# A GRU solved by sweeps: the update gate's kept value goes into PSUM by ScalarE instead of by two matmuls

## The chip, the cores and the metric

The kernel runs on the 8 cores of one Trainium2 chip. Four cores each hold one row of the batch, the other four run the same program on zeros. The metric is the device time of the slowest core in microseconds. The kernel before took 269.7, 271.07 and 271.11 us in three runs (median 271.07).

## The reference, cut to what matters

The part that the change touches is a GRU over 512 time steps and 512 channels, on top of a small attention and a layernorm that are not touched:

```python
def cell(h, x):
    gi = x @ W_ih + b_ih
    gh = h @ W_hh + b_hh
    i_r, i_z, i_n = jnp.split(gi, 3, axis=-1)
    h_r, h_z, h_n = jnp.split(gh, 3, axis=-1)
    r = jax.nn.sigmoid(i_r + h_r)
    z = jax.nn.sigmoid(i_z + h_z)
    n = jnp.tanh(i_n + r * h_n)
    h_new = (1.0 - z) * n + z * h
    return (h_new, h_new)
...
_, hs = jax.lax.scan(cell, initial_state, xs)
...
x = x + _L0_cond_ref(x, 1, ...)      # attention over 8 blocks, projection, layernorm
x = x + _L1_cond_ref(cond_2048, x, W_ih, W_hh, b_ih, b_hh)
```

## The kernel before, in words

The recurrence is not run step by step. The kernel guesses all states, computes the gates of all steps from the guess with matmuls, and solves `h = z * h_before + (1 - z) * n` over time with one scan instruction of VectorE. It repeats this in 12 sweeps: one input sweep, five coarse ones (float16 weights and states), one middle one that computes the products of its states almost exactly and keeps them, four fine ones and a final one. In the fine and final sweeps the matmuls only multiply the small change of the states since the middle sweep (tile `d16`) and add the kept products.

A sweep has 8 items: 2 halves of the time axis (256 steps) by 4 chunks of 128 channels, in the order of the table `ORDER`. Item numbers run from 0 to 95: 0-7 input, 8-47 coarse, 48-55 middle, 56-87 fine, 88-95 final. An item uses the newest state of each chunk of its half that is at least `BEHIND = 3` items old (`renewed`, L197), and takes the chunks oldest first (L777).

What one fine item does, engine by engine:

- TensorE (`products`, L716) puts the reset and candidate products in the two halves of one PSUM bank (three banks `p_rn` in turn) and the update product in another (five banks `p_z`). It first adds the kept value of each gate by identity matmuls, one for the float16 high part (L773) and one for the low part (L775), 6 in all; then 12 matmuls with the weights (L783), three for each chunk of states. It waits for `d_ready` before each chunk.
- ScalarE takes the reset gate (L387), the update gate in two forms, 1 - z and z (L399, L400), and tanh (L409).
- VectorE multiplies the candidate product by the reset gate (L585), adds the input part (L598), both in place in PSUM, and runs the scan (L620).
- GpSimd makes the scan's addend (L307) and the change of the states (`change`, L317).

A middle item has 24 matmuls (L751, L753). VectorE adds the input parts to the reset and update products in the tile `grz` (L564, L566), ScalarE makes gates from them and stores high parts: the candidate's (L383), and reset and update together (L402). VectorE makes the gated product into a tile of SBUF (L582), then the candidate's low part (L587); GpSimd makes the low parts of reset and update in one instruction of 512 elements (L299).

Every engine runs its instructions in order. That order is written by `steps` (L230): each step of an item has a lag for coarse, middle, fine/final and input items, and an instruction stands at the place "item number + lag". The engines meet by semaphores that count items.

At the end (L634, L806 to L826) the kernel counts the steps whose state no longer moves; only if some still do, it enters a repetition in float32 (L817 on).

## Time and profile before

| | |
|---|---|
| three runs | 269.7, 271.07, 271.11 us |
| the profiled execution | 269.56 us, span 267.9 us on its slowest core |
| spans of the 8 cores | 263.4 to 267.9 us |
| TensorE busy | 245.3 us, 92% of the span |
| VectorE busy | 196.2 us, 73% |
| ScalarE busy | 160.0 us, 60% |
| GpSimd busy | 122.6 us, 46% |
| input sweep and all ahead of it | until 83 us |
| coarse sweeps | 83 to 147 us on TensorE |
| middle sweep | 147 to 170 us |
| fine and final sweeps | 170 to 254 us |

The page names engines PE (TensorE matmul), PEld (its weight load), DVE (VectorE), ACT (ScalarE), POOL (GpSimd). A matmul's end is modelled, so matmuls overlap in the rows; the distance from one start to the next is what one costs. The same holds for the other engines: an instruction can start before the one ahead of it has ended. A releaser in brackets names what ended an idle time.

### The profile page before, as it was taken

What the parts mean: (1) busy time and instruction counts of PE and PEld (TensorE: products, weight loads), DVE (VectorE), ACT (ScalarE), POOL (GpSimd) and SP (SyncE); (2) the same over time, 40 slices, a digit from 0 to 9 for tenths busy, and PEclk for the clock granted to TensorE, in tenths of its full rate; (3) what the DMA queues carried; (4) which work ended last, traced back from release to release, by engine and by line L of the source; (5) the groups of instructions that cost most, each with busy time, mean ns of one, the idle gap of its engine ahead of it and who ended that gap; (6) DMA issues with size and microseconds to landing.
All of it is one profiled execution on the core that took longest, in us unless ns stands there. A gap on an engine that the chain in (4) does not pass through costs nothing.

```text
span 267.9 us, 5487 instructions; the slowest of 8 cores (263.4 to 267.9 us)
## 1 busy us (share of the span) xinstructions
PE 245.3 (92%) x1889; PEld 206.6 (77%) x1889; DVE 196.2 (73%) x416; ACT 160.0 (60%) x460; POOL 122.6 (46%) x174
## 2 busy tenths in 40 slices
PE   8795969999999999999997999689999999999970
PEld 6534558888888888888885887468888888888860
DVE  0117495346676999999999789978777777777981
ACT  1022022464887877878877476666666666668940
POOL 1006100221323454454444257788767667677950
PEclk9679797999999999999999999979999999999995
DMA  7899950000000000000000000000000000000021
GB/s 197 184 263 300 342 207 6 0 0 0 4 0 0 0 2 2 4 2 0 0 2 1 2 1 2 0 0 2 2 2 0 4 0 2 0 4 0 2 89 74
DMA packets 4142, 11.44 MB, mean 43 GB/s; under 512 B 768, under 2 KB 768, under 8 KB 4112
## 3 DMA queue, kind: packets, MB, share of 16 engines
q1 hardware_dynamic: 3072, 9.96, 12.1%
q10 hardware_dynamic: 1040, 1.10, 1.8%
q8 instruction: 16, 0.26, 0.4%
q14 instruction: 14, 0.11, 0.1%
HBM read 10.01 MB, written 1.05 MB: 41 GB/s over the span
## 4 chain that ended last, share of the span: by engine, by line
PE 67%; DVE 11%; issue 4%; ACT 2%; DVEq 0%; POOL 0%; ACTq 0%; POOLq 0%
PE p_rn L783 24%; PE p_z L783 12%; PE p_rn L747 11%; PE p_z L747 5%; PE p_rn L773 3%; PE p_rn L775 3%; PE p_z L775 2%; PE p_z L773 2%; DVE h L620 1%; PE p_rn L765 1%; PE p_z L765 1%; ACT wih_sb L383 1%; DVE wo_sb L582 1%; DVE p_rn L598 1%; DVE y L566 1%
## 5 line engine op out<-in xcount | busy, mean ns | idle before, releaser
L307 POOL TENSOR_TENSOR add<-wo_sb,x_sb 128x256 f32<-128x256 f32 x96 | 69.7, 726 | 80.7 <-ACT x_sb L409 61.3
L783 PE MATMUL p_rn<-d,whh 128*128 128x256 f16 x320 | 55.9, 276 | 3.1 <-POOL d L317 3.1
L783 PE MATMUL p_rn<-h,whh 128*128 128x256 f16 x320 | 54.8, 273 | 0.0
L409 ACT ACTIVATE x_sb<-p_rn 128x256 f32<-128x256 f32 x96 | 36.6, 382 | 26.4 <-DVE p_rn L598 21.7
L783 PE MATMUL p_z<-d,whh 128*128 128x256 f16 x160 | 44.1, 276 | 0.0
L783 PE MATMUL p_z<-h,whh 128*128 128x256 f16 x160 | 43.6, 272 | 0.0
L387 ACT ACTIVATE wk_sb<-p_rn 128x256 f32<-128x256 f32 x80 | 30.6, 383 | 20.0 <-PE p_rn L783 19.6
L783 PEld LDWEIGHTS p_rn<-d,whh 128*128 128x128 f16 x320 | 31.3, 99 | 8.0 <-POOL d L317 3.8
L598 DVE TENSOR_TENSOR p_rn<-p_rn,gi 128x256 f32<-128x256 f32 x80 | 34.5, 431 | 2.5
L620 DVE TENSOR_TENSOR_SCAN h<-p_z,h,add 128x256 f16<-128x256 f32 x48 | 35.8, 746 | 0.1
L783 PEld LDWEIGHTS p_rn<-h,whh 128*128 128x128 f16 x320 | 31.0, 98 | 4.2 <-DVE h L620 0.3
L400 ACT ACTIVATE p_z<-p_z 128x256 f32<-128x256 f32 x80 | 31.8, 398 | 0.0
L747 PE MATMUL p_rn<-x1T,wih_sb 128*128 128x256 f32 x128 | 30.7, 396 | 0.7 <-ACT x1T L362 0.7
L399 ACT ACTIVATE wo_sb<-p_z 128x256 f32<-128x256 f32 x80 | 30.7, 384 | 0.0
L620 DVE TENSOR_TENSOR_SCAN h_cur<-p_z,h_cur,add 128x256 f32<-128x256 f32 x40 | 29.6, 741 | 1.1 <-POOL add L307 1.0
L747 PEld LDWEIGHTS p_rn<-x1T,wih_sb 128*128 128x128 f32 x128 | 25.3, 199 | 4.6 <-ACT x1T L362 0.9
L585 DVE TENSOR_TENSOR p_rn<-p_rn,wk_sb 128x256 f32<-128x256 f32 x40 | 17.3, 432 | 14.3 <-ACT wk_sb L387 13.8
L317 POOL TENSOR_TENSOR d<-h_cur,h 128x256 f16<-128x256 f32 x40 | 26.9, 673 | 1.0 <-DVE h_cur L620 1.0
L773 PE MATMUL p_rn<-wih_sb,ident 128*128 128x256 f16 x80 | 20.0, 276 | 0.7 <-ACT x_sb L409 0.7
L673 PE MATMUL p_rn<-blank 128*128 128x256 f16 x141 | 19.2, 300 | 1.1 <-DVE blank L456 1.1
L291 POOL CAST gi_sb<-gi 128x512 f16<-128x512 f32 x8 | 4.9, 609 | 33.1 <-DVE gi L557 33.1
L775 PE MATMUL p_rn<-wih_sb,ident 128*128 128x256 f16 x80 | 20.0, 276 | 0.0
(139 smaller groups left out, 425.4 us busy)
## 6 DMA issues: line engine op xcount, KB each, us to landing
wih_sb<-w_ih SPq DMA_DIRECT2D x4, 768.0 KB, 22.6
whh_sb<-w_hh SPq DMA_DIRECT2D x4, 768.0 KB, 27.9
wk_sb<-wkT SPq DMA_DIRECT2D x1, 1024.0 KB, 11.0
wo_sb<-woT SPq DMA_DIRECT2D x1, 1024.0 KB, 20.4
out<-xb SPq DMA_DIRECT2D x4, 256.0 KB, 2.1
x_sb<-x ACTq DMA_DIRECT2D x2, 256.0 KB, 4.5
x_sb<-x SPq DMA_DIRECT2D x2, 256.0 KB, 4.3
beta_b<-ln_b ACTq DMA_DIRECT2D x1, 256.0 KB, 13.4
```

The costliest lines, as they stand in the source:

```text
L307: pool.tensor_tensor(add[:, i % SLOTS, :], zc[:, i % SLOTS, :], nt[:, i % SLOTS, :], ALU.mult).then_inc(add_ready, 1)
L317: pool.tensor_tensor(d16[(i // ITEMS + 1) % 2][:, chunk(i), cols], states_out(i)[:, chunk(i), cols], at_mid[:, chunk(i), cols], ALU.subtra ...
L387: act.activation(rs[:, i % SLOTS, :], products_r(i), ACT.Sigmoid).then_inc(r_ready, 1)
L399: act.activation(zc[:, i % SLOTS, :], pre, ACT.Sigmoid, scale=-1.0)
L400: act.activation(update(i), pre, ACT.Sigmoid).then_inc(z_ready, 1)
L409: act.activation(nt[:, i % SLOTS, :], products_n(i), ACT.Tanh).then_inc(n_ready, 1)
L598: dve.tensor_tensor(products_n(i), gated, gi[:, chunk(i), GATE_N, seg(i)], ALU.add).then_inc(npre_ready, 1)
L620: dve.tensor_tensor_scan(states[:, chunk(i), s.start + 1:s.stop + 1], update(i), add[:, i % SLOTS, :], states[:, chunk(i), s.start:s.start ...
L747: last = pe.matmul(places[g], wih_sb[:, h, columns(g)], x1T[:, h, s], start=(h == 0 and g != GATE_N), stop=(h == C - 1), skip_group_check= ...
L773: pe.matmul(places[g], ident16[:], base_high[:, c, g, s], start=(g != GATE_N), stop=False, skip_group_check=True)
L775: pe.matmul(places[g], ident16[:], base_low[:, c, g, s], start=False, stop=False, skip_group_check=True)
L783: last = pe.matmul(places[g], whh16[:, h, columns(g)], states_of(i, h)[:, h, s], start=False, stop=(n == C - 1), skip_group_check=True)
```

## The change

1. The kept value of the update gate stays one float32 number in SBUF (`base_z`, in the third of `wih_sb` that is free by then). The middle sweep's VectorE writes it there (L566 before, L577 after). In fine and final items ScalarE copies it into the item's `p_z` bank (`seed`, L408 on, the copy is L414), and TensorE's matmuls add onto it: of the 6 identity matmuls the two for the update gate go. The wait for the bank to be free moves from TensorE to the copy, and TensorE waits for `seeded` after its four identity matmuls.
2. ScalarE's high part and GpSimd's low part in the middle sweep cover the reset gate alone (256 elements instead of 512).
3. In the middle sweep VectorE makes the candidate's low part first (L593), then the gated product in place in PSUM (L597), as in the other sweeps, and the argument (L606) reads it there.
4. The lags of `steps` are changed on ScalarE, VectorE and GpSimd, in middle, fine and final items mostly.
5. The repetition works on 4 chunks of 512 steps instead of 8 items of 256.

```diff
-        base16 = wih_sb[:].bitcast(F16).rearrange("p c (m g t) -> p m c g t", m=2, g=GATES)
+        base16 = wih_sb[:, :, 0:2 * T].bitcast(F16).rearrange("p c (m g t) -> p m c g t", m=2, g=2)
         base_high, base_low = base16[:, 0], base16[:, 1]
+        base_z = wih_sb[:, :, 2 * T:3 * T]
+        KEPT = {GATE_R: 0, GATE_N: 1}
...
-                        pool.tensor_tensor(base_low[:, c, 0:2, s], grz[:, i % SLOTS], base_high[:, c, 0:2, s],
+                        pool.tensor_tensor(base_low[:, c, 0, s], grz[:, i % SLOTS, GATE_R, :], base_high[:, c, 0, s],
                                            ALU.subtract).then_inc(base_low_ready, 1)
...
-                        pre = gi[:, chunk(i), GATE_Z, seg(i)] if kind(i) == INPUT else grz[:, i % SLOTS, GATE_Z, :]
+                        pre = gi[:, chunk(i), GATE_Z, seg(i)] if kind(i) == INPUT else base_z[:, chunk(i), seg(i)]
...
-                        act.activation(base_high[:, chunk(i), 0:2, seg(i)], grz[:, i % SLOTS], ACT.Copy
+                        act.activation(base_high[:, chunk(i), 0, seg(i)], grz[:, i % SLOTS, GATE_R, :], ACT.Copy
                                        ).then_inc(base_high_ready, 1)
+
+                def seed(i):
+
+                    if kind(i) in (FINE, FINAL):
+                        act.wait_ge(h_ready, i - Z_BANKS + 1)
+                        if SWEEPS[i // ITEMS - 1] == MID:
+                            act.wait_ge(grz_ready, i + 1 - (N_COARSE + 1) * ITEMS)
+                        act.copy(update(i), base_z[:, chunk(i), seg(i)]).then_inc(seeded, 1)
...
-                for i, step in steps((1, 1.2, 1, 1.3), (1.6, 1.2, 1.4, 1.3), (2.2, 1.95, 1.95, 2.2),
-                                    (2.4, 2.15, 2.95, 2.9), (4.2, 4.3, 4.3, 3.85)):
-                    (reset_gate, update_gate, tanh, far, squared)[step](i)
+                for i, step in steps((1, 1.3, 1.2, 1.3), (1.6, 1.8, 1.75, 1.3), (2.2, 2.65, 1.95, 2.2),
+                                    (2.4, 1.85, 5.3, 2.9), (4.2, 4.55, 4.3, 3.85), (0, -0.45, -0.2, 0)):
+                    (reset_gate, update_gate, tanh, far, squared, seed)[step](i)
...
-                        dve.tensor_tensor(grz[:, i % SLOTS, GATE_Z, :], update(i), gi[:, c, GATE_Z, s], ALU.add
+                        dve.tensor_tensor(base_z[:, c, s], update(i), gi[:, c, GATE_Z, s], ALU.add
                                           ).then_inc(grz_ready, 1)
...
                     elif kind(i) in (COARSE, MID):
-                        gated = products_n(i) if kind(i) == COARSE else rhn[:, i % SLOTS, :]
-                        dve.scalar_tensor_tensor(out=gated, in0=products_n(i), scalar=b_n, in1=r,
+                        if kind(i) == MID:
+                            dve.scalar_tensor_tensor(out=base_low[:, c, 1, s], in0=products_n(i), scalar=b_n,
+                                                     in1=base_high[:, c, 1, s], op0=ALU.add, op1=ALU.subtract
+                                                     ).then_inc(rest_ready, 1)
+                            dve.wait_ge(rest_ready, i % ITEMS + 1)
+                        dve.scalar_tensor_tensor(out=products_n(i), in0=products_n(i), scalar=b_n, in1=r,
                                                  op0=ALU.add, op1=ALU.mult).then_inc(rhn_ready, 1)
                     else:
                         dve.tensor_tensor(products_n(i), products_n(i), r, ALU.mult).then_inc(rhn_ready, 1)
-                    if kind(i) == MID:
-                        dve.scalar_tensor_tensor(out=base_low[:, c, GATE_N, s], in0=products_n(i), scalar=b_n,
-                                                 in1=base_high[:, c, GATE_N, s], op0=ALU.add, op1=ALU.subtract
-                                                 ).then_inc(rest_ready, 1)
...
-                    if i >= Z_BANKS:
+                    if i >= Z_BANKS and kind(i) not in (FINE, FINAL):
 
                         pe.wait_ge(h_ready, i - Z_BANKS + 1)
...
-                        for g in (GATE_R, GATE_N, GATE_Z):
-                            pe.matmul(places[g], ident16[:], base_high[:, c, g, s], start=(g != GATE_N), stop=False,
+                        for g in (GATE_R, GATE_N):
+                            pe.matmul(places[g], ident16[:], base_high[:, c, KEPT[g], s], start=(g != GATE_N),
+                                      stop=False, skip_group_check=True)
+                            pe.matmul(places[g], ident16[:], base_low[:, c, KEPT[g], s], start=False, stop=False,
                                       skip_group_check=True)
-                            pe.matmul(places[g], ident16[:], base_low[:, c, g, s], start=False, stop=False,
-                                      skip_group_check=True)
+                        pe.wait_ge(seeded, i + 1 - ITEMS * (N_COARSE + 2))
```

ScalarE, items 57 and 58 of the first fine sweep, before: reset gate, the two update gates, tanh.

```order
L387 ACTIVATE wk_sb<-p_rn0 128x256
L399 ACTIVATE wo_sb<-p_z2 128x256
L400 ACTIVATE p_z2<-p_z2 128x256
L409 ACTIVATE x_sb<-p_rn0 128x256
L387 ACTIVATE wk_sb<-p_rn1 128x256
L399 ACTIVATE wo_sb<-p_z3 128x256
L400 ACTIVATE p_z3<-p_z3 128x256
```

The same items after. L390 is the reset gate, L402 and L403 the update gates, L420 tanh.

```order
L390 ACTIVATE wk_sb<-p_rn0 128x256
L402 ACTIVATE wo_sb<-p_z2 128x256
L403 ACTIVATE p_z2<-p_z2 128x256
L414 COPY p_z4<-wih_sb 128x256
L420 ACTIVATE x_sb<-p_rn0 128x256
L390 ACTIVATE wk_sb<-p_rn1 128x256
L402 ACTIVATE wo_sb<-p_z3 128x256
L403 ACTIVATE p_z3<-p_z3 128x256
L414 COPY p_z0<-wih_sb 128x256
```

The copy for item 59 (bank `p_z4`) stands between the update gates and tanh of item 57; the rest keeps its order.

VectorE in the middle sweep before, from the gated product of item 50 (`p_rn2`) on: gated product, low part, argument of the same item, then the two sums of item 51 and the scan of item 49.

```order
L582 SCALAR_TENSOR_TENSOR wo_sb<-p_rn2,bhh_sb,wk_sb 128x256
L587 SCALAR_TENSOR_TENSOR wih_sb<-p_rn2,bhh_sb,wih_sb 128x256
L598 TENSOR_TENSOR p_rn2<-wo_sb,gi 128x256
L564 TENSOR_TENSOR y<-p_rn0,gi 128x256
L566 TENSOR_TENSOR y<-p_z1,gi 128x256
L620 SCALAR_TENSOR_TENSOR h_cur<-p_z4,h_cur,add 128x256
```

The same place after.

```order
L593 SCALAR_TENSOR_TENSOR wih_sb<-p_rn2,bhh_sb,wih_sb 128x256
L597 SCALAR_TENSOR_TENSOR p_rn2<-p_rn2,bhh_sb,wk_sb 128x256
L575 TENSOR_TENSOR y<-p_rn0,gi 128x256
L577 TENSOR_TENSOR wih_sb<-p_z1,gi 128x256
L606 TENSOR_TENSOR p_rn2<-p_rn2,gi 128x256
L628 SCALAR_TENSOR_TENSOR h_cur<-p_z4,h_cur,add 128x256
```

The low part stands ahead of the gated product, which now writes `p_rn`, and the argument has moved behind the two sums of the next item.

GpSimd at the step from the middle to the fine sweeps before. `add` is an addend (items 55, 56, 57 in turn), `wih_sb` a low part (items 54 and 55), `d16_1` a change of the middle sweep (items 54 and 55), `d16_0` that of item 56.

```order
L307 TENSOR_TENSOR add<-wo_sb,x_sb 128x256
L317 TENSOR_TENSOR d16_1<-h_cur,h16_0 128x256
L299 TENSOR_TENSOR wih_sb<-y,wih_sb 128x2x256
L317 TENSOR_TENSOR d16_1<-h_cur,h16_0 128x256
L307 TENSOR_TENSOR add<-wo_sb,x_sb 128x256
L299 TENSOR_TENSOR wih_sb<-y,wih_sb 128x2x256
L307 TENSOR_TENSOR add<-wo_sb,x_sb 128x256
L317 TENSOR_TENSOR d16_0<-h_cur,h16_0 128x256
```

The same place after, one addend earlier (items 54, 55, 56, 57).

```order
L309 TENSOR_TENSOR add<-wo_sb,x_sb 128x256
L301 TENSOR_TENSOR wih_sb<-y,wih_sb 128x256
L319 TENSOR_TENSOR d16_1<-h_cur,h16_0 128x256
L309 TENSOR_TENSOR add<-wo_sb,x_sb 128x256
L301 TENSOR_TENSOR wih_sb<-y,wih_sb 128x256
L309 TENSOR_TENSOR add<-wo_sb,x_sb 128x256
L319 TENSOR_TENSOR d16_1<-h_cur,h16_0 128x256
L309 TENSOR_TENSOR add<-wo_sb,x_sb 128x256
L319 TENSOR_TENSOR d16_0<-h_cur,h16_0 128x256
```

The change of item 55 (the last `d16_1`) now stands behind the addend of item 56, and each low part ahead of its item's change.

## Rows read from the trace of the kernel before

**Rows 1.** The page, busy us, share of the span and instructions of each engine.

```profile
PE 245.3 (92%) x1889; PEld 206.6 (77%) x1889; DVE 196.2 (73%) x416; ACT 160.0 (60%) x460; POOL 122.6 (46%) x174
```

**Rows 2.** Busy time by stretch: each engine's busy us (instructions), then granted clock, DMA.

```profile
170.00:180.00 10.00, 6.71 (x43) 4.88 (x44) 9.07 (x18) 6.83 (x21) 7.90 (x10) 0.83 0.00 0
...
200.00:210.00 10.00, 10.00 (x93) 8.93 (x92) 7.72 (x16) 6.60 (x20) 6.94 (x11) 1.00 0.01 2
```

**Rows 3.** Timeline of a fine sweep: start us, duration, engine, line, operation.

```profile
200.59 0.38 PE L783 MATMUL p_rn<-d,whh 128*128 128x256 f16 x2
...
201.01 0.38 ACT L387 ACTIVATE wk_sb<-p_rn 128x256 f32<-128x256 f32 x1 [0.24 <-PE p_rn L783]
...
201.43 0.43 DVE L585 TENSOR_TENSOR p_rn<-p_rn,wk_sb 128x256 f32<-128x256 f32 x1 [0.42 <-ACT wk_sb L387]
...
201.56 0.39 ACT L400 ACTIVATE p_z<-p_z 128x256 f32<-128x256 f32 x1
...
201.90 0.43 DVE L598 TENSOR_TENSOR p_rn<-p_rn,gi 128x256 f32<-128x256 f32 x1
...
202.24 0.74 DVE L620 TENSOR_TENSOR_SCAN h_cur<-p_z,h_cur,add 128x256 f32<-128x256 f32 x1
...
202.36 0.38 ACT L409 ACTIVATE x_sb<-p_rn 128x256 f32<-128x256 f32 x1 [0.41 <-DVE p_rn L598]
...
202.56 0.38 PE L783 MATMUL p_rn<-d,whh 128*128 128x256 f16 x2
...
202.82 0.72 POOL L307 TENSOR_TENSOR add<-wo_sb,x_sb 128x256 f32<-128x256 f32 x1 [0.61 <-ACT x_sb L409]
...
203.51 0.67 POOL L317 TENSOR_TENSOR d<-h_cur,h 128x256 f16<-128x256 f32 x1
```

**Rows 4.** Timeline of VectorE in the middle sweep, one repeat.

```profile
157.31 0.48 DVE L582 SCALAR_TENSOR_TENSOR wo_sb<-p_rn,bhh_sb,wk_sb 128x256 f32<-128x256 f32 x1 [0.19 <-ACT wih_sb L383]
157.72 0.48 DVE L587 SCALAR_TENSOR_TENSOR wih_sb<-p_rn,bhh_sb,wih_sb 128x256 f16<-128x256 f32 x1
158.30 0.99 DVE L598 TENSOR_TENSOR p_rn<-wo_sb,gi 128x256 f32<-128x256 f32 x1
...
159.53 0.41 DVE L566 TENSOR_TENSOR y<-p_z,gi 128x256 f32<-128x256 f32 x1
159.86 0.73 DVE L620 TENSOR_TENSOR_SCAN h_cur<-p_z,h_cur,add 128x256 f32<-128x256 f32 x1
160.78 0.48 DVE L582 SCALAR_TENSOR_TENSOR wo_sb<-p_rn,bhh_sb,wk_sb 128x256 f32<-128x256 f32 x1 [0.19 <-ACT wih_sb L383]
```

**Rows 5.** Timeline of VectorE in the last coarse sweep, a scan and its follower.

```profile
140.91 0.74 DVE L620 TENSOR_TENSOR_SCAN h<-p_z,h,add 128x256 f16<-128x256 f32 x1
141.57 0.46 DVE L582 SCALAR_TENSOR_TENSOR p_rn<-p_rn,bhh_sb,wk_sb 128x256 f32<-128x256 f32 x1
```

**Rows 6.** Timeline of GpSimd in the middle sweep.

```profile
157.84 1.16 POOL L299 TENSOR_TENSOR wih_sb<-y,wih_sb 128x512 f16<-128x512 f32 x1
```

**Rows 7.** Timeline of TensorE and GpSimd where TensorE waits longest.

```profile
147.38 0.27 PE L751 MATMUL p_rn<-h,whh 128*128 128x256 f16 x1 [2.00 <-DVE x1T L629]
...
174.55 0.67 POOL L317 TENSOR_TENSOR d<-h_cur,h 128x256 f16<-128x256 f32 x1 [0.18 <-DVE h_cur L620]
...
175.28 0.39 PE L783 MATMUL p_rn<-d,whh 128*128 128x256 f16 x2 [2.96 <-POOL d L317]
```

**Rows 8.** Timeline of the final sweep and the end.

```profile
249.78 0.73 POOL L329 TENSOR_TENSOR x1T<-h_fin,h_cur 128x256 f32<-128x256 f32 x1
...
254.33 1.09 PE L802 MATMUL p_z<-ident,h_fin 128*128 128x128 f32 x8
...
262.77 0.14 DVE L663 TENSOR_SCALAR flag<-still_all 1x1 int32<-1x1 f32 x1
```

**Rows 9.** Groups by line: busy us, mean ns of one, idle before.

```profile
L704 PE MATMUL p_z<-wo_sb,att_b 128*128 128x512 f32 x8 | 5.3, 825 | 3.2 <-DVE att_b L503 3.2
...
L380 ACT ACTIVATE wk_sb<-y 128x256 f32<-128x256 f32 x8 | 3.3, 417 | 4.6 <-DVE y L566 4.6
```

More of the change, by code:

```diff
@@ L330, in movement @@
                                            ALU.subtract).then_inc(moved_ready, 1)
-                for i, step in steps((2.1, 1.9, 2.5, 2.5), (4.05, 3, 3.6, 4.2), (1.65, 1.2, 2.15, 1.6),
-                                    (1.65, 3.65, 2, 1.75), (3.6, 3.7, 3.8, 3.7)):
+                for i, step in steps((2.2, 3.1, 2.5, 2.5), (4.05, 3.6, 3.6, 4.2), (1.65, 2.1, 3.3, 1.6),
+                                    (2.25, 3.2, 2, 1.75), (3.6, 3.7, 3.8, 3.7)):
                     (addend, change, narrowed, low_part, movement)[step](i)
@@ L645, in _ @@
                 last = TOTAL - 1
-                for i, step in steps((0.3, 0.9, 1.6, 1), (0.75, 1.65, 1.3, 1.3), (2.35, 3.15, 2.95, 2.3),
-                                    (1.25, 1.9, 1.8, 1.8), (2.87, 3.08, 2.73, 4.35), (5, 4.4, 5, 4.4)):
+                for i, step in steps((0.3, 1, 1.6, 1), (0.75, 1.45, 1.3, 1.3), (2.35, 3.15, 2.95, 2.3),
+                                    (1.25, 2.05, 1.45, 1.8), (2.87, 3.18, 2.73, 4.35), (5, 4.75, 5, 4.4)):
                     if i == last and step in (1, 2):
@@ L816, in cond_resid_gru @@
             nc.sync.wait_ge(out_stored, 16 * N)
+            r_pre, z_pre, r_gate, z_gate = y[:, 0, :], y[:, 1, :], wk_sb[:, 0, :], wk_sb[:, 1, :]
+            keep, gated, new = wo_sb[:, 0, :], wo_sb[:, 1, :], wo_sb[:, 2, :]
+            before_tanh, candidate, addend = x_sb[:, 0, :], x_sb[:, 1, :], x_sb[:, 2, :]
+            step, step_sq, step_still = x1T[:, 0, :], x1T[:, 1, :], x1T[:, 2, :]
             with nc.Fori(0, T):
@@ L825, in _ @@
                         def _(pe):
-                            for i in range(ITEMS):
-                                if i:
-                                    pe.wait_ge(r_h, i)
-                                for g in (GATE_R, GATE_Z, GATE_N):
-                                    place = p_z[0][:, 0:L] if g == GATE_N else p_rn[0][:, g * L:g * L + L]
+                            for c in range(C):
+                                if c:
+                                    pe.wait_ge(r_h, c)
+                                for g, place in ((GATE_R, p_rn[0]), (GATE_Z, p_rn[1]), (GATE_N, p_z[0])):
                                     for h in range(C):
-                                        col = g * D + chunk(i) * P
-                                        last = pe.matmul(place, whh_sb[:, h, col:col + P], h_fin[:, h, seg(i)],
+                                        col = g * D + c * P
+                                        last = pe.matmul(place[:], whh_sb[:, h, col:col + P], h_fin[:, h, 0:T],
                                                          start=(h == 0), stop=(h == C - 1))
                                 last.then_inc(r_products, 1)
-                            pe.wait_ge(r_still, ITEMS)
-                            pe.matmul(p_z[3][0:1, 0:ITEMS], ones_col[:], still_n[:, 0:ITEMS], start=True, stop=True
+                            pe.wait_ge(r_still, C)
+                            pe.matmul(p_z[3][0:1, 0:C], ones_col[:], still_n[:, 0:C], start=True, stop=True
                                       ).then_inc(r_sum, 1)
@@ new lines, in _ @@
+                            for c in range(C):
+                                dve.wait_ge(r_products, c + 1)
+                                dve.tensor_tensor(r_pre, p_rn[0][:], gi[:, c, GATE_R, :], ALU.add)
+                                dve.tensor_tensor(z_pre, p_rn[1][:], gi[:, c, GATE_Z, :], ALU.add).then_inc(r_grz, 1)
+                                dve.wait_ge(r_rz, c + 1)
+                                dve.scalar_tensor_tensor(out=gated, in0=p_z[0][:], scalar=bhh_sb[:, GATE_N, c:c + 1],
+                                                         in1=r_gate, op0=ALU.add, op1=ALU.mult).then_inc(r_rhn, 1)
+                                dve.wait_ge(r_add, c + 1)
+                                dve.tensor_tensor_scan(new, z_gate, addend, h_fin[:, c, 0:1], ALU.mult, ALU.add
+                                                       ).then_inc(r_new, 1)
+                                dve.wait_ge(r_new, c + 1)
+                                dve.tensor_tensor(step, new, h_fin[:, c, 1:T + 1], ALU.subtract).then_inc(r_moved, 1)
+                                dve.wait_ge(r_moved, c + 1)
+                                dve.tensor_tensor(step_sq, step, step, ALU.mult).then_inc(r_sq, 1)
+                                dve.wait_ge(r_sq, c + 1)
+                                dve.tensor_scalar(step_still, step_sq, SETTLED * SETTLED, None, ALU.is_le,
+                                                  ALU.add, accum_out=still_n[:, c:c + 1]).then_inc(r_still, 1)
+                                dve.tensor_copy(h_fin[:, c, 1:T + 1], new).then_inc(r_h, 1)
@@ L870, in _ @@
                             dve.wait_ge(r_sum, 1)
[L871 removed]
+                            dve.tensor_reduce(still_all[:], p_z[3][0:1, 0:C], AXX, ALU.add).then_inc(r_read, 1)
                             dve.wait_ge(r_read, 1)
```

66 lines of the change are left out of this document (18 added, 48 removed).

## The prediction

> **What bounds the kernel now.** I read the page first: TensorE (PE) is busy for 92% of the span [rows 1]. A mean says nothing of a stage, so next the windows: in the fine sweeps (200 to 210 us) PE is busy all the time at full clock, while around the end of the middle sweep (170 to 180 us) it is busy for two thirds and the granted clock is 0.83 [rows 2]. So two stages with different limits are touched, and I read each in the timeline.
>
> *Fine sweeps.* Items are numbered 0 to 95: input 0-7, coarse 8-47, middle 48-55, fine 56-87, final 88-95. The last matmul pair of item 68 starts at 200.59, that of item 69 at 202.56: 1.97 us per item, 18 matmuls of 0.1094 [rows 3]. Behind it runs a chain that the reader should follow by its starts: ScalarE (ACT) gate r of item 68 at 201.01 (0.04 after the pair ends), VectorE (DVE) product 201.43, argument 201.90, ACT tanh 202.36, GpSimd (POOL) addend 202.82, POOL change of state of item 67 at 203.51, done 204.18 [rows 3]. Every step starts 0.03 to 0.08 after the one ahead ends, so it has no slack inside. An item of even number reads, for its last three matmuls, the change of the item three before it: item 70 needs that of 67, at 200.59 + 2 x 1.97 = 204.53. A change that ends at 175.22 lets a matmul start at 175.28, 0.06 later [rows 7], so this one is ready at 204.24: 0.29 early. PE bounds the stage, the chain stands just behind it.
>
> *Middle sweep.* VectorE's sequence repeats every 3.47 us (157.31 to 160.78) [rows 4], while PE's 24 matmuls want 24 x 0.1094 = 2.63. The argument (L598) reads two SBUF operands and takes 0.99 while GpSimd's L299 runs beside it (158.30 to 159.29 against 157.84 to 159.00) [rows 4, 6]. Since the low half waits for ScalarE's copy, which waits for L566, DVE is also idle for 0.19. At its end PE waits 2.96 us for a change, until 175.28 [rows 7].
>
> **The change part by part.**
>
> *Two matmuls less in each of 40 items (fine, final).* Worth 2 x 0.1094 = 0.219 per item, if nothing else is late. But what is late next is the chain: with 16 matmuls item 70's last pair would come at 200.59 + 32 x 0.1094 = 204.09, and the change is there at 204.24. Two items therefore take 204.24 - 200.59 = 3.65 and not 3.50: 1.825 per item, a gain of 0.145. From r of item 58 to r of item 88 that is 30 x 0.145 = 4.35.
>
> *One ScalarE copy more per item.* Its order is r, the two z gates, copy for the item two later, tanh. SBUF to PSUM at this shape isn't in the trace; nearest are 0.39 (PSUM to PSUM, 201.56) [rows 3] and 0.417 (SBUF to SBUF, L380) [rows 9], bounds 0.38 to 0.46; I take 0.40. The second z gate ends at 201.95 and tanh must wait for the argument until 202.36 [rows 3]: the copy lies in that gap of 0.41, above all as it can start before the gate has drained (from r at 201.01 to the second gate at 201.56 are two steps of 0.27). Without that cover it would delay tanh by at most 0.05, once in two items, 0.8 in all. It now holds the wait on the state of five items before, which PE had; queued behind it stands only tanh, and that state is two items old. PE needs the copy only after four identity matmuls, 0.9 after it ends. Cost: nothing.
>
> *Middle sweep.* The argument reads PSUM in place: in the fine sweep the same form takes 0.43 with a POOL change running beside it (201.90) [rows 3], so 0.99 goes. Start to start, low half to gated product is 0.58 (157.72 to 158.30 has the same wait of the engine on itself), gated product to preactivations 0.41 (157.31 to 157.72), those two 0.33 each (159.53 to 159.86) [rows 4], argument 0.34 (201.90 to 202.24) [rows 3], scan 0.66 (140.91 to 141.57) [rows 5]: 2.65. From L566 to the low half ScalarE needs 1.25 (159.53 to 160.78) [rows 4]; the second preactivation, argument and scan now fill that with 0.33 + 0.34 + 0.66 = 1.33, so the idle 0.19 is hidden. DVE 2.65 and PE 2.63 tie. From item 50 to 55 that is five times 0.82 = 4.1; with some tenths at the start, the change of item 53, which lets item 56 finish, moves from 175.28 to about 171.05.
> POOL's low half drops from 512 to 256 elements, from 1.16 [rows 6] to between 0.58 and 1.16; I take 0.67, as its change [rows 3]. ScalarE's copy halves as well. Neither is on the path in the sweep.
>
> *The step from middle to fine.* Here GpSimd's order costs something: the change of item 55 now stands behind the addend of item 56. After 171.05: r of 56 at 171.45, DVE still has the scan of 54 (it waits for POOL's addend 54 until 171.74), so product 172.40, argument 172.87, tanh 173.33 to 173.71; POOL addend 55 and low half 55 until 174.47, addend 56, change 55 from 175.16 to 175.83; item 58's last pair at 175.89 and its r at 176.32, against 201.01 - 10 x 1.97 = 181.31 before (ten items at PE's pace). Gain up to here 4.99. PE idles about 1.0 and 1.4 us in this stretch; an idle of 2.00 ahead of 147.38 [rows 7] was not followed by a lower clock, so I let it stay at 2.4 GHz and the half-rate stretch of before (the 0.83) go.
>
> *Final sweep.* POOL has addend 0.72, change 0.67 [rows 3] and movement 0.73 [rows 8], a few hundredths less each as they overlap: 2.0 per item, over 1.825, for items 88 to 91 [rows 8]. The far squares move behind the r gate of items 92 to 95, ahead of square, gates and tanh, and hold tanh of 92 up by 0.45. By the same hand schedule the first transposes (254.33) [rows 8] come 13.66 after r of item 88; before it is 13.92 (r of 88 at 201.01 + 20 x 1.97 = 240.41). Gain 0.26, not 1.0. The tail behind is the same order; the last far square ends with the last square's check, cost under 0.05.
>
> *Repetition.* The flag is written at 262.77 [rows 8] and no instruction of the repetition follows: it isn't entered, its edits cost nothing.
>
> Sum: 4.99 + 4.35 + 0.26 = 9.6. The profiled execution took 269.56 (span 267.9 and 1.7 around it): 260.0. The runs shown lie 0.1 to 1.5 above it, so I forecast 260.5.
>
> **Rivals.**
> A. *PE stays the bound.* If the chain shortens by 0.15 (a step less queued than I read), an item takes 1.75: 30 x 0.219 = 6.6 for 4.35, so 257.7. Against it: the chain's steps follow each other without a gap.
> B. *Less from the middle sweep, or a clock drop.* The tie of DVE and PE may lose tenths at every exchange; at a period of 3.0 five repeats lose 1.8. If the two idles bring the half rate back as at 170 to 180, some 16 matmuls cost another 1.7. Either alone gives 262.2, both 264.
> C. *ScalarE becomes the bound.* If nothing overlapped, r, two gates, copy of 0.46 and tanh were 2.0 per item, against 1.825: 37 items lose 6.5, 267. Against it: r and the second gate start only 0.55 apart, with another gate between [rows 3].
> D. *Slower: the copied value doesn't survive.* The place is the z bank of each fine item: its first matmul now adds onto what ScalarE wrote. No row shows a matmul adding onto a value of ScalarE. If it overwrote, the states would not settle, the flag would be set and the repetition entered. One pass is 48 matmuls of 512 columns in float32; at L704 four of them took 5.3 us of PE [rows 9], so 64 us, and a time above 320; it decides from one unsettled element.
> The Trainium skill (PSUM — Partial Sum Buffer, The four PSUM rules) says that ScalarE's writes neither set nor clear the bits by which a matmul without a start flag adds or overwrites: it adds where an earlier matmul left the bit set. By that rule the value survives here, as middle and coarse sweeps have written these columns by matmul and no start comes between; no run shows it yet.
>
> **How the numbers follow.** Forecast 55% (own range 259 to 262), A 15%, B 20%, C 4%, D 4%, no gain at all 2%. The range 257 to 264 leaves out C, D and tails of A and B. A measurement here tells 0.5% (1.4 us) from no change. Faster by more: 0.92; within: 0.03; slower: 0.05.
>
> **What would show it.** In the profile after: matmul pairs of fine items in a pattern of two, 3.65 for two items, with a short wait on POOL's change only at even items; no wait of PE on the copy; the L598 of the middle sweep at 0.43 and its period near 2.65; one wait of 1.0 to 1.4 at items 56 and 58 and a clock of 1.00 there. Waits on POOL at every item, on tanh or on the copy, or a middle sweep above 3.0, would prove the steps wrong.

## The result, and the profile after

The changed kernel takes 256.86 us (median of 4 runs, 255.69 to 258.05), the kernel before in the same job 270.86: a ratio of 0.949, with a 95% interval of 0.942 to 0.956. It is faster, as forecast, but by more: 260.5 was forecast, and the result lies 0.14 below the range, less than its four runs differ among themselves. The profiled execution took 255.7 us, its span 254.0 on core 7. One run each of e2 and e4 fell in a slower state of the chip, and their medians below leave it out.

First the page of the changed kernel: busy us, share of the span, instructions by engine.

```profile
PE 237.6 (94%) x1809; PEld 196.8 (77%) x1809; DVE 190.8 (75%) x416; ACT 168.5 (66%) x500; POOL 118.6 (47%) x174
```

Against [rows 1], PE lost 80 matmuls and ScalarE got 40 instructions more. The shares say nothing of where 14 us went, so I go by stages.

**Middle sweep.** VectorE's timeline in it (start, duration, engine, line, operation), one repeat:

```profile
156.37 0.46 DVE L593 SCALAR_TENSOR_TENSOR wih_sb<-p_rn,bhh_sb,wih_sb 128x256 f16<-128x256 f32 x1
156.86 0.49 DVE L597 SCALAR_TENSOR_TENSOR p_rn<-p_rn,bhh_sb,wk_sb 128x256 f32<-128x256 f32 x1
...
158.00 0.42 DVE L606 TENSOR_TENSOR p_rn<-p_rn,gi 128x256 f32<-128x256 f32 x1
158.33 0.74 DVE L628 TENSOR_TENSOR_SCAN h_cur<-p_z,h_cur,add 128x256 f32<-128x256 f32 x1
158.99 0.46 DVE L593 SCALAR_TENSOR_TENSOR wih_sb<-p_rn,bhh_sb,wih_sb 128x256 f16<-128x256 f32 x1
```

The low half (L593) comes every 2.62 us (156.37 to 158.99), and the argument (L606) takes 0.42 where [rows 4] had 0.99; forecast were 2.65 and 0.43. The idle 0.19 ahead of the first instruction is gone. PE's 24 matmuls take 2.63 as well, so VectorE and PE are level here.

**Step to the fine sweeps.** Busy time of each engine in two stretches, then the granted clock:

```profile
170.00:175.00 5.00, 3.68 (x32) 3.04 (x32) 4.12 (x9) 3.95 (x14) 4.77 (x8) 1.00 0.00 0
175.00:180.00 5.00, 4.77 (x43) 4.05 (x44) 3.76 (x8) 4.11 (x14) 3.67 (x7) 1.00 0.00 0
```

PE still waits a little, but at full clock, where [rows 2] showed 0.83. Its two waits in this stretch, 0.84 and 1.17 us for a change of GpSimd's, at items 56 and 58:

```profile
170.38 0.39 PE L792 MATMUL p_rn<-d,whh 128*128 128x256 f16 x2 [0.84 <-POOL d L319]
175.23 0.39 PE L792 MATMUL p_rn<-d,whh 128*128 128x256 f16 x2 [1.17 <-POOL d L319]
```

**Fine sweeps.** The timeline of two items:

```profile
178.88 0.39 PE L792 MATMUL p_rn<-d,whh 128*128 128x256 f16 x2
...
179.31 0.38 ACT L390 ACTIVATE wk_sb<-p_rn 128x256 f32<-128x256 f32 x1 [0.17 <-PE p_rn L792]
...
181.06 0.38 ACT L390 ACTIVATE wk_sb<-p_rn 128x256 f32<-128x256 f32 x1
...
181.61 0.39 ACT L403 ACTIVATE p_z<-p_z 128x256 f32<-128x256 f32 x1
...
181.81 0.67 POOL L319 TENSOR_TENSOR d<-h_cur,h 128x256 f16<-128x256 f32 x1
181.91 0.37 ACT L414 COPY p_z<-wih_sb 128x256 f32<-128x256 f32 x1
181.95 0.43 DVE L606 TENSOR_TENSOR p_rn<-p_rn,gi 128x256 f32<-128x256 f32 x1
...
182.41 0.38 ACT L420 ACTIVATE x_sb<-p_rn 128x256 f32<-128x256 f32 x1
182.53 0.39 PE L792 MATMUL p_rn<-d,whh 128*128 128x256 f16 x2
...
182.96 0.38 ACT L390 ACTIVATE wk_sb<-p_rn 128x256 f32<-128x256 f32 x1 [0.17 <-PE p_rn L792]
```

The reset gate (L390) comes at 179.31, 181.06, 182.96: 1.75 and 1.90 by turns, 3.65 for two items, as worked out from [rows 3]. The pair of matmuls at 182.53 starts 0.05 after POOL's change ends (181.81 + 0.67 = 182.48): the chain bounds every second item. The copy (L414) takes 0.37 and ends at 182.28; tanh waits until 182.41 for the argument, not for the copy.

**The end.** The flag's write on core 7, whose span ends at 254.0, then what the DMA queues moved from the flag to the end of the span, in the changed kernel and in the kernel before (262.77 to 267.9; queue and kind, packets, MB, share):

```profile
252.62 0.14 DVE L671 TENSOR_SCALAR flag<-still_all 1x1 int32<-1x1 f32 x1
```

```profile
DMA packets 0, 0.00 MB, mean 0 GB/s; under 512 B 0, under 2 KB 0, under 8 KB 0
```

```profile
DMA packets 3, 0.03 MB, mean 6 GB/s; under 512 B 0, under 2 KB 0, under 8 KB 0
...
q8 instruction: 1, 0.02, 1.3%
q14 instruction: 2, 0.02, 0.9%
```

Here is what was not forecast. After the flag the kernel before needs another 267.9 - 262.77 = 5.1 us [rows 8], the changed one 254.0 - 252.62 = 1.4. What the program has left to do there is to read the flag and to jump over the repetition. In the kernel before instruction packets are moved in that time; in the changed one none are.

The stages by their ends, in us (the profiled cores, 0 before and 7 after; r is the start of an item's reset gate on ScalarE):

| stretch | before | after | gain | forecast |
|---|---|---|---|---|
| start of the span to first matmul of the middle sweep | 147.38 | 146.83 | 0.55 | 0 |
| from there to r of item 58 | 33.93 | 28.83 | 5.10 | 4.99 |
| to r of item 88 | 59.10 | 54.81 | 4.29 | 4.35 |
| to the first output transposes | 13.92 | 13.66 | 0.26 | 0.26 |
| to the flag | 8.44 | 8.49 | -0.05 | 0 |
| from the flag to the end | 5.13 | 1.38 | 3.75 | 0 |

The first line is no gain of the change: the cores of one execution reach that point between 142.4 and 147 us.

### The profile page after: what moved, and what is told of

It is laid out like the page before. It is cut to its first block, busy times and chain, and to the rows that moved or that the text cites. A ratio compares the mean times of both kernels' runs of the same rounds, so it can differ in the third digit from the quotient of the medians.

```text
span 254.0 us, 5367 instructions; the slowest of 8 cores (249.7 to 254.0 us)
## 1 busy us (share of the span) xinstructions
PE 237.6 (94%) x1809; PEld 196.8 (77%) x1809; DVE 190.8 (75%) x416; ACT 168.5 (66%) x500; POOL 118.6 (47%) x174
## 4 chain that ended last, share of the span: by engine, by line
PE 65%; DVE 11%; issue 4%; ACT 3%; POOL 1%; POOLq 0%; ACTq 0%; DVEq 0%
PE p_rn L792 24%; PE p_z L792 11%; PE p_rn L755 11%; PE p_z L755 5%; PE p_rn L783 3%; PE p_rn L781 3%; DVE p_rn L606 2%; DVE h L628 2%; PE p_rn L773 1%; PE p_z L773 1%; DVE p_rn L597 1%; PE p_rn L759 1%; PE p_rn L761 1%; DVE xb L651 1%; DVE wih_sb L593 1%
## 5 line engine op out<-in xcount | busy, mean ns | idle before, releaser
L420 ACT ACTIVATE x_sb<-p_rn 128x256 f32<-128x256 f32 x96 | 36.7, 382 | 12.1 <-DVE p_rn L589 4.4
L390 ACT ACTIVATE wk_sb<-p_rn 128x256 f32<-128x256 f32 x80 | 30.7, 384 | 14.8 <-PE p_rn L792 14.3
L606 DVE TENSOR_TENSOR p_rn<-p_rn,gi 128x256 f32<-128x256 f32 x88 | 37.9, 431 | 2.6
L792 PEld LDWEIGHTS p_rn<-d,whh 128*128 128x128 f16 x320 | 29.6, 98 | 11.0 <-POOL d L319 7.7
L403 ACT ACTIVATE p_z<-p_z 128x256 f32<-128x256 f32 x80 | 32.0, 400 | 0.0
L402 ACT ACTIVATE wo_sb<-p_z 128x256 f32<-128x256 f32 x80 | 30.9, 386 | 0.0
L755 PE MATMUL p_rn<-x1T,wih_sb 128*128 128x256 f32 x128 | 29.0, 380 | 0.7 <-ACT x1T L364 0.7
L755 PEld LDWEIGHTS p_rn<-x1T,wih_sb 128*128 128x128 f32 x128 | 24.2, 190 | 4.1 <-ACT x1T L364 0.9
L597 DVE SCALAR_TENSOR_TENSOR p_rn<-p_rn,bhh_sb,wk_sb 128x256 f32<-128x256 f32 x48 | 22.7, 472 | 0.6 <-ACT wk_sb L390 0.3
L783 PE MATMUL p_rn<-wih_sb,ident 128*128 128x256 f16 x80 | 19.6, 273 | 0.0
```

Source lines behind the costliest of these rows:

```text
L390: act.activation(rs[:, i % SLOTS, :], products_r(i), ACT.Sigmoid).then_inc(r_ready, 1)
L402: act.activation(zc[:, i % SLOTS, :], pre, ACT.Sigmoid, scale=-1.0)
L403: act.activation(update(i), pre, ACT.Sigmoid).then_inc(z_ready, 1)
L420: act.activation(nt[:, i % SLOTS, :], products_n(i), ACT.Tanh).then_inc(n_ready, 1)
L597: dve.scalar_tensor_tensor(out=products_n(i), in0=products_n(i), scalar=b_n, in1=r, op0=ALU.add, op1=ALU.mult).then_inc(rhn_ready, 1)
L606: dve.tensor_tensor(products_n(i), products_n(i), gi[:, chunk(i), GATE_N, seg(i)], ALU.add).then_inc(npre_ready, 1)
```

## Experiments

The stretches below are read on a core with full granted clock from the middle sweep on, since a lowered clock ahead of it (last section) adds 1.7 us to some cores; the times are those of the slowest core, as always.

**e1: the old repetition in the changed kernel.** The body of the repetition is that of before, with 96 matmuls of 256 columns for 48 of 512, and nothing else differs from the changed kernel. PE's part of it:

```diff
-for c in range(C):
-    for g, place in ((GATE_R, p_rn[0]), (GATE_Z, p_rn[1]), (GATE_N, p_z[0])):
+for i in range(ITEMS):
+    for g in (GATE_R, GATE_Z, GATE_N):
         for h in range(C):
```

> The changed kernel with the repetition of before (eight items of 256 steps: 96 matmuls in its body instead of 48); everything up to the flag is as changed. Theory: the end behind the flag is shorter in the changed kernel because the program jumps over a shorter body. Then the stretch from the flag's write to the end of the span goes from 1.4 us back to about 5.0, and the time from 256.9 to about 260.4, ratio to before 0.961. Rival: the end is shorter for another reason (the order of the last stores, or the earlier work itself). Then it stays at 1.4 and the time at 256.9.

Measured: 260.1 us, ratio 0.960 (0.953 to 0.968). The sweeps are those of the changed kernel (28.83, 54.83, 13.66), and from the flag to the end it takes 4.4 to 4.8 us on the eight cores. The theory holds: the length of the body that is not entered decides, though a little less comes back than was expected (5.0).

**e2: the new repetition alone, in the kernel before.**

```diff
-for i in range(ITEMS):
-    for g in (GATE_R, GATE_Z, GATE_N):
+for c in range(C):
+    for g, place in ((GATE_R, p_rn[0]), (GATE_Z, p_rn[1]), (GATE_N, p_z[0])):
         for h in range(C):
```

> The kernel before with the repetition on 512 steps and nothing else of the change. Theory (a jump over a shorter body): the flag is written at the same place, some 262.8 us in on the slowest core, the stretch behind it falls from 5.0 to about 1.4 us, and the time from 270.9 to about 267.3, ratio 0.987. Rival (the end is shorter for another reason, as the prediction's 'its edits cost nothing' would have it): no change, 270.9, 5.0 behind the flag.

Measured: 267.1 us, ratio 0.989 (0.985 to 0.993), and 1.4 to 1.5 us behind the flag on all eight cores. So this edit, costed at nothing, is alone worth 3.0 us (1.9 to 4.1 by the interval, of the 270 of the kernel before).

**e3: only PE's body long.** Each matmul of 512 columns in the repetition is split into two of 256; VectorE's, ScalarE's and GpSimd's bodies stay short.

```diff
-for h in range(C):
-    last = pe.matmul(place[:], whh_sb[:, h, col:col + P], h_fin[:, h, 0:T], ...)
+for half in (slice(0, L), slice(L, T)):
+    for h in range(C):
+        last = pe.matmul(place[:, half], whh_sb[:, h, col:col + P], h_fin[:, h, half], ...)
```

> The changed kernel, with each matmul of 512 columns of the repetition's body written as two of 256, so that PE's body is as long as before (96 matmuls) and the bodies of the other engines stay short. If the jump over PE's body alone decides: about 5.0 us behind the flag and 260.4. If the bodies of the other engines decide (theirs was the second sort of instruction packets in the end of before): 1.4 and 256.9. If both count: 2 to 4 and 258 to 259.

Measured: 258.97 us. The flag's write on core 0, span 257.8, and the DMA queues from there to the end:

```profile
253.24 0.14 DVE L671 TENSOR_SCALAR flag<-still_all 1x1 int32<-1x1 f32 x1
```

```profile
DMA packets 2, 0.02 MB, mean 5 GB/s; under 512 B 0, under 2 KB 0, under 8 KB 0
...
q8 instruction: 1, 0.02, 1.5%
q14 instruction: 1, 0.01, 0.7%
```

4.56 us, and the instruction packets are back; on the eight cores 4.4 to 4.9, as in e1. So PE's body alone brings back what e1 brought back. The second queue (q14), which the expectation put down to the bodies of the other engines, moves a packet although those bodies are short; which engine's it is the traces don't tell. The Trainium skill (Runtime: NRT & Kernel Launch, Instruction fetch mechanics) says that an engine fetches its instructions ahead in order, in 16 KiB blocks of 256, and that a taken jump to a place outside the two blocks at hand waits for a DMA of the target's. The packets and the 3 us agree. By its block, as an estimate: a float32 matmul shows in the trace as two weight loads and two matmuls, so the long body has 96 x 4 = 384 instructions, more than a block, and the short one 192, less than one. From which length on the jump gets dear was not measured.

**e4: no copy.** PE waits for the state of five items before in its place. The update gate's kept part is left out of the fine and final items, so the states are other ones, and the flag is compared with -1, so that the repetition isn't entered.

```diff
-act.copy(update(i), base_z[:, chunk(i), seg(i)]).then_inc(seeded, 1)
...
-dve.tensor_scalar(flag[:], still_all[:], float(T * D + P * ITEMS), None, ALU.is_lt
+dve.tensor_scalar(flag[:], still_all[:], -1.0, None, ALU.is_lt
...
-pe.wait_ge(seeded, i + 1 - ITEMS * (N_COARSE + 2))
+pe.wait_ge(h_ready, i - Z_BANKS + 1)
```

> The changed kernel without ScalarE's copy: the update gate's kept part is left out of the fine and final items, PE waits for the state of five items before in place of the copy, and the flag's comparison is made against -1 so that the repetition isn't entered. Theory (the copy lies in the gap ahead of tanh and costs nothing): two fine items in 3.65 us as with the copy, time 256.9, at most 0.8 less. Rival (the copy holds up tanh, or PE's wait on it costs): two items in 3.50 to 3.60, time 254 to 256.

Measured: 256.2 us against 256.9, a ratio to the kernel before of 0.949 in both, with an interval here of 0.940 to 0.957: no difference shows. Two fine items take 3.65 to 3.67, and r of item 88 comes as late as in the changed kernel. The copy costs nothing in the fine sweeps. In the final sweep it is 13.43 instead of 13.66: the copy costs 0.23 there, where ScalarE also has the squares.

**e5: the copy without the middle sweep's part.** Low half and gated product of the candidate stand as before, and the lags of the middle sweep are those of before:

```diff
-dve.scalar_tensor_tensor(out=base_low[:, c, 1, s], ...); dve.wait_ge(rest_ready, ...)
-dve.scalar_tensor_tensor(out=products_n(i), ...)
+dve.scalar_tensor_tensor(out=rhn[:, i % SLOTS, :], ...)
+dve.scalar_tensor_tensor(out=base_low[:, c, 1, s], ...)
... (lags)
```

> The changed kernel with the middle sweep's part undone: the gated product goes to SBUF again and the low half of the candidate is made behind it, with the lags of before for the middle sweep; the copy and the short repetition stay. Theory (three gains that add): the argument of the middle sweep takes about 1.0 again, the sweep's period is about 3.5, r of item 58 comes some 33.5 us after the sweep's first matmul (28.8 in the changed kernel), the fine sweeps keep 3.65 per two items, and the time is 256.9 + 4.6 = 261.5. Rival (the middle sweep's gain was hidden behind PE, or the fine sweeps take it back): 257 to 259.

Measured: 259.6 us, ratio 0.962 (0.957 to 0.967), 2 us less than expected; r of item 58 comes 29.92 after the sweep's first matmul (core 7), expected was 33.5. VectorE in its middle sweep, core 7:

```profile
157.20 0.48 DVE L593 SCALAR_TENSOR_TENSOR wo_sb<-p_rn,bhh_sb,wk_sb 128x256 f32<-128x256 f32 x1 [0.19 <-ACT wih_sb L386]
157.60 0.48 DVE L598 SCALAR_TENSOR_TENSOR wih_sb<-p_rn,bhh_sb,wih_sb 128x256 f16<-128x256 f32 x1
158.18 0.50 DVE L609 TENSOR_TENSOR p_rn<-wo_sb,gi 128x256 f32<-128x256 f32 x1
...
160.19 0.48 DVE L593 SCALAR_TENSOR_TENSOR wo_sb<-p_rn,bhh_sb,wk_sb 128x256 f32<-128x256 f32 x1 [0.19 <-ACT wih_sb L386]
```

The argument (L609) still reads two SBUF operands, but takes 0.50 and not 0.99, and the period is 2.99 and not 3.47. What else changed there is GpSimd's low half, which is half as long with the copy, and ScalarE's high part with it. GpSimd's rows in the same stretch:

```profile
156.19 0.73 POOL L309 TENSOR_TENSOR add<-wo_sb,x_sb 128x256 f32<-128x256 f32 x1 [0.79 <-ACT x_sb L420]
157.09 0.68 POOL L319 TENSOR_TENSOR d<-h_cur,h 128x256 f16<-128x256 f32 x1 [0.17 <-DVE h_cur L631]
157.73 0.67 POOL L301 TENSOR_TENSOR wih_sb<-y,wih_sb 128x256 f16<-128x256 f32 x1
```

It now ends at 158.40, and the argument 0.28 behind it (158.18 + 0.50); before, it ran from 157.84 to 159.00 [rows 6], and the argument, begun at 158.30, ended 0.29 behind it [rows 4]. So it is in all 48 repeats of before and all 48 of e5 in which the two overlap: the argument ends 0.27 to 0.30 behind GpSimd's low half, though that takes 1.16 in the one and 0.67 in the other. The Trainium skill (SBUF — State Buffer, SBUF: two separate sides) has a rule for it: a VectorE operation with two SBUF inputs and a GpSimd operation that reads SBUF share one pair of ports, the first holds it to its end, and the other waits. The rows agree. So the two parts of the change don't add: the copy, with the shorter low half that goes with it, already takes 0.48 of the 0.85 from the middle sweep's period. At the step to the fine sweeps PE waits 1.47 us for the copy in this run, which it does nowhere in the changed kernel.

**e6: the middle sweep's part alone, in the kernel before.**

```diff
-dve.scalar_tensor_tensor(out=rhn[:, i % SLOTS, :], ...)
-dve.scalar_tensor_tensor(out=base_low[:, c, GATE_N, s], ...)
+dve.scalar_tensor_tensor(out=base_low[:, c, GATE_N, s], ...); dve.wait_ge(rest_ready, ...)
+dve.scalar_tensor_tensor(out=products_n(i), ...)
... (lags)
```

> The kernel before with the middle sweep's part alone: low half first, gated product in place, and the changed lags of the middle sweep; six identity matmuls per fine item, no copy, the long repetition. Theory: period of the middle sweep 2.65, r of item 58 some 29.2 us after the sweep's first matmul (33.9 before), 1.97 per fine item as before, about 5.0 behind the flag; gain 4.7, time about 265.5, ratio 0.983. Rival (without the lighter POOL low half of 256 elements the sweep stays longer, as its 1.16 and the other POOL steps come to more than 2.65): period 2.8 to 3.2, gain 2 to 4.

Measured: 265.1 us, ratio 0.986 (0.981 to 0.991). GpSimd's long low half and VectorE beside it:

```profile
158.32 1.16 POOL L299 TENSOR_TENSOR wih_sb<-y,wih_sb 128x512 f16<-128x512 f32 x1
```

```profile
156.85 0.46 DVE L582 SCALAR_TENSOR_TENSOR wih_sb<-p_rn,bhh_sb,wih_sb 128x256 f16<-128x256 f32 x1
...
158.48 0.42 DVE L595 TENSOR_TENSOR p_rn<-p_rn,gi 128x256 f32<-128x256 f32 x1
...
159.47 0.46 DVE L582 SCALAR_TENSOR_TENSOR wih_sb<-p_rn,bhh_sb,wih_sb 128x256 f16<-128x256 f32 x1
```

The argument reads PSUM in place and takes 0.42 with GpSimd's 1.16 running beside it all the time: the period is 2.62 without the shorter low half, and the rival falls. r of item 58 comes 29.52 after the sweep's first matmul (33.93 before): 4.41 of the 5.10 by this part alone, and 0.69 more with the rest of the change.

**e7: one matmul more in each fine and final item,** adding zeros:

```diff
+pe.matmul(places[GATE_N], ident16[:], blank[:], start=False, stop=False)
 pe.wait_ge(seeded, i + 1 - ITEMS * (N_COARSE + 2))
```

> The changed kernel with one more matmul in every fine and final item, which adds zeros to the candidate's place. Theory (the chain through POOL's change bounds two items at 3.65): two items of 17 matmuls take PE 34 x 0.1094 = 3.72, so two items take 3.72, 0.07 more, and the time grows by about 19 x 0.07 = 1.3 to 258.2. Rival (PE bounds the fine sweeps): two items take 3.87, and the time grows by 19 x 0.22 = 4.2 to 261.

Measured: 257.3 us; two items take 3.72, which is PE's 34 matmuls. Of the 0.22 that a pair was given, 0.15 lies in the time in which PE waited for the chain; 30 items cost 55.82 - 54.81 = 1.0.

**e8: the change of odd items ahead of the next addend.** Three numbers of the lag tables become three each, for even fine, odd fine and final items: POOL's change, ACT's tanh and DVE's scan.

```diff
-(4.05, 3.6, 3.6, 4.2)
+(4.05, 3.6, (3.6, 3.1, 3.6), 4.2)
-(2.2, 2.65, 1.95, 2.2)
+(2.2, 2.65, (2.3, 1.95, 1.95), 2.2)
-(2.35, 3.15, 2.95, 2.3)
+(2.35, 3.15, (2.95, 2.4, 2.95), 2.3)
```

> The changed kernel with another order in the fine sweeps' odd items: POOL's change goes ahead of the next item's addend, VectorE's scan ahead of the next item's argument, and the tanh of even items stands behind the next r gate. Theory (the chain that sets 3.65 is r, product, argument, tanh, addend, change in POOL's order): the change no longer waits for the addend, PE bounds, two items take 3.50, 16 pairs gain 0.15 each, 2.4 in all, time about 254.5. Rival (VectorE or ScalarE, whose order is now tighter, bound instead): 3.65 or more, time 257 or above.

Measured: 255.0 us, ratio 0.947 (0.942 to 0.952). Two items take 3.50, from r of item 58 to r of item 88 52.55 instead of 54.81. POOL and a reset gate of it:

```profile
190.77 0.72 POOL L312 TENSOR_TENSOR add<-wo_sb,x_sb 128x256 f32<-128x256 f32 x1 [0.41 <-ACT x_sb L423]
...
191.45 0.68 POOL L322 TENSOR_TENSOR d<-h_cur,h 128x256 f16<-128x256 f32 x1
...
192.36 0.67 POOL L322 TENSOR_TENSOR d<-h_cur,h 128x256 f16<-128x256 f32 x1 [0.23 <-DVE h_cur L631]
192.39 0.38 ACT L393 ACTIVATE wk_sb<-p_rn 128x256 f32<-128x256 f32 x1 [0.53 <-PE p_rn L795]
...
193.13 0.73 POOL L312 TENSOR_TENSOR add<-wo_sb,x_sb 128x256 f32<-128x256 f32 x1
```

Two changes (191.45, 192.36) now stand ahead of the next addend (193.13), and two items take what PE's own 32 matmuls take, 32 x 0.1094 = 3.50. So the wait for the change was the link that held 3.65. The edit changes the orders of ScalarE and VectorE with GpSimd's; what GpSimd's alone would give was not run. The final sweep gives 0.56 back (14.22 for 13.66).

**e9: three orders at once.** e8, the change of middle items 0.15 earlier in POOL's order, and ScalarE's far squares (by a function `late`) behind the last tanh:

```diff
-(4.05, 3.6, (3.6, 3.1, 3.6), 4.2)
+(4.05, 3.45, (3.6, 3.1, 3.6), 4.2)
-(2.4, 1.85, 5.3, 2.9)
+(2.4, 1.85, late, 2.9)
```

> The changed kernel with three changes of order: the fine sweeps' odd items as in e8 (change ahead of the next addend); the middle sweep's changes on POOL a step earlier, so that the change of item 55 goes ahead of the addend of item 56; and ScalarE's eight far squares moved behind the last tanh instead of ahead of four of them. Theory: pairs of fine items 3.50; r of item 58 some 0.4 us earlier than 28.8 after the sweep's first matmul at undisturbed clock; from r of item 88 to the first transposes 13.3 (14.19 in e8), since ScalarE's 2.1 per item there falls to 1.8; in all 1.3 under e8's 255.0, so 253.7, ratio to before 0.942. Rival (POOL with three steps per item sets the final sweep, and the earlier change only moves the wait to the next one): no difference from e8, 255.0.

Measured: 254.5 us, ratio 0.939 (0.934 to 0.945). r of item 58 comes 28.42 after the middle sweep's first matmul, 0.4 earlier, as expected. The final sweep's 13.95 misses the expected 13.3, and GpSimd's rows say why:

```profile
234.25 0.68 POOL L324 TENSOR_TENSOR d<-h_fin,h 128x256 f16<-128x256 f32 x1
234.88 0.73 POOL L336 TENSOR_TENSOR x1T<-h_fin,h_cur 128x256 f32<-128x256 f32 x1
235.56 0.74 POOL L314 TENSOR_TENSOR add<-wo_sb,x_sb 128x256 f32<-128x256 f32 x1
236.25 0.68 POOL L324 TENSOR_TENSOR d<-h_fin,h 128x256 f16<-128x256 f32 x1
```

Change, movement and addend follow each other without a gap, 2.00 per item (234.25 to 236.25): the rival was right there, GpSimd sets items 88 to 91. In the changed kernel, too, its changes of these items come 2.00 to 2.01 apart at first.

**e11: a second copy,** into the unused half of the same bank (two copies into the one place, e10, gave no time):

```diff
+act.copy(p_z[i % Z_BANKS][:, L:2 * L], base_z[:, chunk(i), seg(i)])
 act.copy(update(i), base_z[:, chunk(i), seg(i)]).then_inc(seeded, 1)
```

> The changed kernel with a second copy ahead of ScalarE's copy, of the same shape, into the unused half of the same PSUM bank; nobody reads it. Theory (the one copy just fills the gap between the second gate and tanh, 0.41 in the kernel before): the second finds no room and delays every tanh by 0.2 to 0.3, which lengthens the chain of each pair: two items take 3.85 to 3.95 instead of 3.65, the time grows by 3.5 to 5 to about 261. Rival (ScalarE has more slack than the gap shows): 3.65 to 3.70, time 257 to 258.

Measured: 259.6 us; two items take 3.76, 0.10 more, between the two theories. Its ScalarE and the argument:

```profile
191.31 0.37 ACT L414 COPY p_z<-wih_sb 128x256 f32<-128x256 f32 x1
191.35 0.43 DVE L607 TENSOR_TENSOR p_rn<-p_rn,gi 128x256 f32<-128x256 f32 x1
191.60 0.39 ACT L415 COPY p_z<-wih_sb 128x256 f32<-128x256 f32 x1
...
191.90 0.39 ACT L421 ACTIVATE x_sb<-p_rn 128x256 f32<-128x256 f32 x1
```

The copies start 0.29 apart, so one occupies ScalarE for 0.29 and not 0.37. After an argument that starts at 191.35, tanh starts 0.55 later, where 0.46 was usual (181.95 to 182.41): it is now held by ScalarE. One copy left some 0.2 of slack, a second uses it up and 0.1 more.

**e12 and e13: the changed kernel and e9 again, on one chip.**

> The changed kernel as it is, beside the next run on the same chip. Expected 256.9 again, ratio to before 0.949; in its profile 1.4 to 1.5 behind the flag, 3.65 per two fine items, and no core with a lower clock between the middle and the fine sweep (175 to 180), though some after the idle ahead of the middle sweep (145 to 150).

> The three changes of order of e9, beside the changed kernel on the same chip. Theory (they are worth what the traces showed: 2.3 in the fine sweeps, 0.5 at the exchange from middle to fine, less 0.3 lost in the final sweep): 2.4 under the changed kernel, about 254.4, ratio 0.939. Rival (the difference lay in the chips and in the clock after the idle ahead of the middle sweep): within 0.5 of the changed kernel.

Measured: 257.4 (ratio 0.953, 0.948 to 0.957) and 254.6 (0.942, 0.938 to 0.946). The theory of e13 holds: the traces give 2.3 (fine) + 0.4 (exchange) - 0.3 (final) = 2.4, the medians 2.9. e9 beats both kernels, by 1.1% of the changed one.

## Why the prediction missed

The step that failed is the paragraph on the repetition: "it isn't entered, its edits cost nothing". It looked at the cost of running the body and not at the cost of passing it, so the sum holds this term at nothing. That it isn't entered was right. But the stretch from the flag (262.77 [rows 8]) to the end of the span (267.9) held 5.1 us in which no engine works, and the prediction named no cause for them. e1 to e3 show it: PE's jump over a body of 96 matmuls costs some 3 us more than over 48. With the 3.75 us read from the two traces the prediction's own sum would be 269.56 - 9.6 - 3.75 = 256.2, and the measured median is 256.9. The forecast of 260.5 is off by 3.6, about the size of this one term.

The other steps, in their order:

- *Two matmuls less.* Right in mechanism and size: 3.65 for two items, 4.29 against 4.35 (but see the step to fine for what the clock has in it). e7 and e8 show that the chain through POOL's change bounds two items, and not PE, so rival A (PE as the bound) was wrong for this kernel, and its 3.50 is what e8 reaches.
- *The copy.* It takes 0.37 (0.40 taken) and costs nothing in the fine sweeps; the slack was 0.2 larger than worked out, since the next operation starts 0.29 after the copy's start. In the final sweep, which the step didn't look at, it costs 0.23 (e4).
- *Middle sweep.* The period came out (2.62, forecast 2.65), with GpSimd's low half at 0.67 to 0.68, as taken. Two of the step's sentences were too narrow: that GpSimd's shorter low half isn't on the path (e5: alone with the copy it brings 3.47 to 2.99), and that 0.99 goes because the argument reads PSUM (e6: enough, but not needed for most of it).
- *The step to fine.* 5.10 against 4.99, PE waits 0.84 and 1.17 us at items 56 and 58, where 1.0 and 1.4 were worked out, and the clock stays up. But the argument for the clock, that an idle of 2.00 ahead of [rows 7]'s 147.38 wasn't followed by a lower one, was one core's luck: on 4 of the 8 cores of before it was followed by one (last section). There is luck in the sizes, too. Core 0 of before is one whose clock fell at this step. A core on which it did not (e2, core 1) took 33.33 to r of item 58 and 59.59 from there to r of item 88; against it the two gains are 4.50 and 4.78. Their sum hardly differs, 9.28 for 9.39: at full clock PE came to the next items sooner and waited there for changes, 0.89 and 0.31 us more.
- *Final sweep.* 13.66, as forecast to the hundredth. Some of that is luck, as the copy's 0.23 stood in no term. e9 adds that POOL, at 2.00 per item, sets items 88 to 91.
- *Rival D.* The repetition wasn't entered: no instruction follows the flag's write, so the states settled on the copied values, and a matmul without a start flag adds onto what ScalarE wrote there. The rule of the Trainium skill (PSUM — Partial Sum Buffer, The four PSUM rules) said so, and this run agrees.
- *Rivals B and C.* Neither came: the middle sweep lost nothing at its exchanges (2.62), and ScalarE holds up tanh only with a second copy (e11).

The range was too narrow at its lower end, since no term for the end of the kernel stood in it.

## What to carry to other kernels

Read the stretch behind the last useful instruction as you read any other stage: 5 us without a busy engine need a cause, and code that never runs can be it, since the jump over it is paid on each launch. Two edits that cure the same stall don't add: apply each alone, in the sum too, before they are put into one line. Where a chain goes round through an engine that isn't busy (GpSimd at 47%), the order of two of its operations can matter as much as a matmul: e8's orders gave 2.3 us in the fine sweeps, and e7's extra matmul cost 1.0.
